# A graph-attention layer: a_sa as one row spread by two matmuls, and a new order of the opening

### What is the reference?

```python
# x: 2048 x 256; adj: 2048 x 2048; W_sa, W_gcnb: 256 x 256; a_sa, Wa, Wb: 1 x 512
attn_a = sigmoid(concat([adj @ x, x], 1) @ Wa.T + ba)
attn_b = sigmoid(concat([adj @ x, x], 1) @ Wb.T + bb)
h = x @ W_sa
s_left, s_right = h @ a_sa[0, :256], h @ a_sa[0, 256:]
e = where(adj != 0, exp(-leaky_relu(s_left[:, None] + s_right[None, :], 0.01)), 0)
x_a = (e / (sum(e, 1) + 1e-5)) @ h
x_b = adj @ (x @ W_gcnb) + b_gcnb
out = layernorm(x + sigmoid(attn_a * x_a + attn_b * x_b))
```

### What does the change do?

The row a_sa (1 x 512) was broadcast by DMA to 128 partitions, 256 KB, on SyncE's queue. Now it is loaded as one row on ScalarE's queue, VectorE splits it into a rounded part and a rest, and TensorE spreads both over the partitions by two matmuls with a row of ones into the bank `acc_g[0]`, from where VectorE's products read it. The rows of the gates move from SyncE's queue to ScalarE's, behind W_gcnb and ahead of a_sa and W_sa. VectorE rounds W_gcnb after the row of a and the gate columns, no longer ahead of them, and the score columns ahead of the splits of x tiles 2 and 3. On TensorE the fillers become 12, 1 and 1, the gate rows are transposed ahead of x tile 0, the transposes of tiles 2 to 5 move up, tile 2's first pass waits until the products with a_sa are done, and the passes of W_sa's rest come last in a tile's projection, for tiles 0 and 1 after both tiles' other passes. GpSimd's rest of W_sa waits for the rounded score columns.

```diff
--- before.py
+++ after.py
@@ -32,7 +32,7 @@
     FIRST = PRO
     HEAD = 4
     LAST = TILES - 1
-    WARM = (14, 2, 1)
+    WARM = (12, 1, 1)
     PAIRS = TILES // 2
 
 
@@ -89,7 +89,10 @@
         e_lo = sb("e_lo", [P, E, QB * P], F32R)
 
 
-        a_spread = expo[:, 1, 0:2].rearrange("p k i -> p (k i)")
+
+        a_row = expo[0:1, 1, 0:2].rearrange("p k i -> p (k i)")
+        a_hi, a_lo = e_lo[0:1, 0], e_lo[0:1, 1]
+        ones_row = e_hi[0:1, 1, 0:P]
         xT_hi = e_hi[:, 2:4].rearrange("p e (t d) -> p (e t) d", d=D)
         xT_lo = e_lo[:, 2:4].rearrange("p e (t d) -> p (e t) d", d=D)
         row = sb("row", [P, ROWS, D])
@@ -104,6 +107,8 @@
         acc_e = [psum(f"acc_e{i}") for i in range(2)]
         acc_g = [psum(f"acc_g{i}") for i in range(2)]
 
+        a_spread = acc_g[0]
+
 
 
         def bank_g(t):
@@ -116,6 +121,10 @@
         w_gcnb_in = sem("w_gcnb_in")
         gate_rows_in = sem("gate_rows_in")
         a_in = sem("a_in")
+        ones_ready = sem("ones_ready")
+        a_hi_ready = sem("a_hi_ready")
+        a_lo_ready = sem("a_lo_ready")
+        a_spread_ready = sem("a_spread_ready")
         biases_in = sem("biases_in")
         x_loaded = [sem(f"x_loaded{i}") for i in range(PAIRS)]
         adj_loaded = [sem(f"adj_loaded{i}") for i in range(ADJ_IN)]
@@ -216,11 +225,6 @@
         def _(sp):
 
             nc.sync.dma_start(x_in[:, 0], x_pairs[0]).then_inc(x_loaded[0], 16)
-            nc.sync.dma_start(gate_rows[0:2 * KC, :],
-                              Wa.rearrange("o (c p) -> (o c) p", p=P)).then_inc(gate_rows_in, 16)
-            nc.sync.dma_start(gate_rows[2 * KC:4 * KC, :],
-                              Wb.rearrange("o (c p) -> (o c) p", p=P)).then_inc(gate_rows_in, 16)
-            nc.sync.dma_start(a_spread, a_sa.partition_broadcast(P)).then_inc(a_in, 16)
             for n in range(1, PAIRS):
                 if n >= 2:
                     sp.wait_ge(x_loaded[n - 2], LOADED)
@@ -284,7 +288,7 @@
                                     w_hi[:, :, C_G:C_G + D].bitcast(F32), ALU.subtract).then_inc(w_gcnb_lo, 1)
 
             pool.wait_ge(w_sa_hi, 1)
-            pool.wait_ge(score_w, 2 * KC)
+            pool.wait_ge(small_hi, 2)
             nc.gpsimd.tensor_tensor(w_lo[:, :, 0:D], w_raw[:, :, 0:D], w_hi[:, :, 0:D].bitcast(F32),
                                     ALU.subtract).then_inc(w_sa_lo, 1)
 
@@ -338,7 +342,7 @@
 
             def rest_g(t):
                 pe.wait_ge(xT_lo_ready, t + 1)
-                multiply_hi(bank_g(t), xT_lo, t, C_G, G_COLS, False).then_inc(proj_g_done, 1)
+                multiply_hi(bank_g(t), xT_lo, t, C_G, G_COLS, False, True).then_inc(proj_g_done, 1)
 
             def project_e(t):
                 if t < 2:
@@ -351,23 +355,28 @@
                     pe.wait_ge(w_sa_hi, 1)
                     pe.wait_ge(small_hi, 2)
                 multiply_hi(bank_e(t), xT_hi, t, 0, E_COLS, True)
+                multiply_hi(bank_e(t), xT_lo, t, 0, E_COLS, False)
+                if t >= 2:
+                    rest_e(t)
+
+            def rest_e(t):
                 if t == 0:
                     pe.wait_ge(w_sa_lo, 1)
                     pe.wait_ge(score_w_lo, 1)
-                multiply_lo(bank_e(t), t, 0, E_COLS)
-                multiply_hi(bank_e(t), xT_lo, t, 0, E_COLS, False).then_inc(proj_e_done, 1)
-
-            def multiply_hi(ps, xt, t, col, cols, first):
+                multiply_lo(bank_e(t), t, 0, E_COLS, True).then_inc(proj_e_done, 1)
+
+            def multiply_hi(ps, xt, t, col, cols, first, end=False):
                 for k in range(KC):
                     last = nc.tensor.matmul(ps[:, 0:cols], xt[:, t % PRO, k * P:(k + 1) * P],
                                             w_hi[:, k, col:col + cols], start=(first and k == 0),
-                                            stop=(not first and k == KC - 1))
+                                            stop=(end and k == KC - 1))
                 return last
 
-            def multiply_lo(ps, t, col, cols):
+            def multiply_lo(ps, t, col, cols, end=False):
                 for k in range(KC):
-                    nc.tensor.matmul(ps[:, 0:cols], xT_hi[:, t % PRO, k * P:(k + 1) * P], w_lo[:, k, col:col + cols],
-                                     start=False, stop=False)
+                    last = nc.tensor.matmul(ps[:, 0:cols], xT_hi[:, t % PRO, k * P:(k + 1) * P],
+                                            w_lo[:, k, col:col + cols], start=False, stop=(end and k == KC - 1))
+                return last
 
             def keep_busy(count):
                 for _ in range(count):
@@ -376,30 +385,41 @@
             pe.wait_ge(warm_ready, 1)
             keep_busy(WARM[0])
             pe.wait_ge(ident_ready, 1)
-            transpose_x(0)
-            keep_busy(WARM[1])
             pe.wait_ge(gate_rows_in, 2 * LOADED)
             nc.tensor.transpose(tr[3][:, 0:4 * KC], gate_rows[:], ident[0:4 * KC, 0:4 * KC]).then_inc(gate_cols_tr, 1)
+            keep_busy(WARM[1])
+            transpose_x(0)
             transpose_x(1)
+            pe.wait_ge(ones_ready, 1)
+            pe.wait_ge(a_hi_ready, 1)
+            nc.tensor.matmul(a_spread[:, 0:2 * D], ones_row, a_hi, start=True, stop=False)
+            pe.wait_ge(a_lo_ready, 1)
+            nc.tensor.matmul(a_spread[:, 0:2 * D], ones_row, a_lo, start=False, stop=True).then_inc(a_spread_ready, 1)
             keep_busy(WARM[2])
             leading_g(0)
             leading_g(1)
             pe.wait_ge(gate_w_lo, 1)
+            transpose_x(2)
+            transpose_x(3)
             pe.wait_ge(w_gcnb_lo, 1)
             for t in range(2):
                 multiply_lo(bank_g(t), t, C_G, G_COLS)
-            transpose_x(2)
-            transpose_x(3)
             for t in range(2):
                 rest_g(t)
+            pe.wait_ge(score_w, 2 * KC)
             for t in range(2, HEAD):
                 leading_g(t)
                 multiply_lo(bank_g(t), t, C_G, G_COLS)
+            transpose_x(4)
+            transpose_x(5)
             for t in range(2, HEAD):
                 rest_g(t)
-            transpose_x(4)
-            transpose_x(5)
-            for t in range(HEAD):
+
+            for t in range(2):
+                project_e(t)
+            for t in range(2):
+                rest_e(t)
+            for t in range(2, HEAD):
                 project_e(t)
 
             def spread_sl(grp):
@@ -542,6 +562,11 @@
 
             nc.scalar.dma_start(w_raw[:, :, C_G:C_G + D],
                                 W_gcnb.rearrange("(k p) d -> p k d", p=P)).then_inc(w_gcnb_in, 16)
+            nc.scalar.dma_start(gate_rows[0:2 * KC, :],
+                                Wa.rearrange("o (c p) -> (o c) p", p=P)).then_inc(gate_rows_in, 16)
+            nc.scalar.dma_start(gate_rows[2 * KC:4 * KC, :],
+                                Wb.rearrange("o (c p) -> (o c) p", p=P)).then_inc(gate_rows_in, 16)
+            nc.scalar.dma_start(a_row, a_sa).then_inc(a_in, 16)
             nc.scalar.dma_start(w_raw[:, :, 0:D], W_sa.rearrange("(k p) d -> p k d", p=P)).then_inc(w_sa_in, 16)
             split_x(0)
             split_x(1)
@@ -686,15 +711,20 @@
                 take_h(t)
 
             nc.vector.memset(e_hi[:, 0, 0:2 * P].bitcast(F32), 0.0).then_inc(warm_ready, 1)
+            nc.vector.memset(ones_row.bitcast(F32), 1.0).then_inc(ones_ready, 1)
+            dve.wait_ge(a_in, LOADED)
+            nc.vector.tensor_copy(a_hi, a_row).then_inc(a_hi_ready, 1)
+            dve.wait_ge(a_hi_ready, 1)
+            nc.vector.tensor_tensor(a_lo, a_row, a_hi.bitcast(F32), ALU.subtract).then_inc(a_lo_ready, 1)
             gate_cols = tr[3][:, 0:4 * KC].rearrange("p (b o k) -> p k o b", b=2, o=2)
             gate_w_hi = w_hi[:, :, C_NBR:C_NBR + 4].rearrange("p k (o b) -> p k o b", o=2)
-            dve.wait_ge(w_gcnb_in, LOADED)
-            nc.vector.tensor_copy(w_hi[:, :, C_G:C_G + D], w_raw[:, :, C_G:C_G + D]).then_inc(w_gcnb_hi, 1)
             dve.wait_ge(gate_cols_tr, 1)
             nc.vector.tensor_copy(gate_w_hi, gate_cols).then_inc(small_hi, 1)
             dve.wait_ge(small_hi, 1)
             nc.vector.tensor_tensor(w_lo[:, :, C_NBR:C_NBR + 4].rearrange("p k (o b) -> p k o b", o=2),
                                     gate_cols, gate_w_hi.bitcast(F32), ALU.subtract).then_inc(gate_w_lo, 1)
+            dve.wait_ge(w_gcnb_in, LOADED)
+            nc.vector.tensor_copy(w_hi[:, :, C_G:C_G + D], w_raw[:, :, C_G:C_G + D]).then_inc(w_gcnb_hi, 1)
             for t in range(2):
                 split_x(t)
 
@@ -705,14 +735,14 @@
                     accum_out=w_raw[:, k, C_LR + side:C_LR + side + 1]).then_inc(score_w, 1)
 
             dve.wait_ge(w_sa_in, LOADED)
-            dve.wait_ge(a_in, LOADED)
+            dve.wait_ge(a_spread_ready, 1)
             for k in range(KC):
                 for side in range(2):
                     multiply_a(k, side)
+            dve.wait_ge(score_w, 2 * KC)
```

(3 more changed lines are left out.)

### What did one profiled run look like?

The page is one execution under the profiler, slowest core; times in us unless marked ns, Lnnn a source line. Parts: engine busy times, 40 slices in busy tenths (PEclk is TensorE's granted clock), DMA queues, the critical chain, the costliest instruction groups (busy, mean ns, idle before and its releaser), DMA issues.

```text
span 191.5 us, 4363 instructions
## 1 busy us (share of the span) xinstructions
PE 184.6 (96%) x1527; PEld 183.7 (96%) x1527; DVE 160.4 (84%) x460; ACT 141.3 (74%) x337; POOL 53.3 (28%) x75
## 2 busy tenths in 40 slices
PE   7999999999999999999999999999999999999980
PEld 7899999999999999999999999999999999999970
DVE  0898899799999999888898888888888989897653
ACT  2578989999978988787878787788787878642320
POOL 1530011011260614333333333333313131323131
PEclk9999999999999999999999999999999999999997
DMA  6779899999999795959697968575905000000100
GB/s 177 238 153 240 180 207 158 63 183 145 216 193 205 159 181 108 178 91 142 108 123 128 118 134 154 97 153 98 153 27 113 27 0 27 5 27 0 33 27 27
DMA packets 41398, 22.97 MB, mean 120 GB/s; under 512 B 34312, under 2 KB 39072, under 8 KB 41376
## 3 DMA queue, kind: packets, MB, share of 16 engines
q1 hardware_dynamic: 38352, 12.99, 35.7%
q0 software_dynamic: 2480, 9.18, 29.5%
q10 hardware_dynamic: 544, 0.52, 0.8%
HBM read 20.58 MB, written 2.11 MB: 118 GB/s over the span
## 4 chain that ended last, share of the span: by engine, by line
PE 96%; DVE 1%; POOLq 0%; issue 0%; ACT 0%; POOL 0%
PE acc_e L463 16%; PE acc_g L439 16%; PE acc_e L456 16%; PE acc_e L458 15%; PE acc_g L442 15%; PE acc_e L362 4%; PE acc_g L362 4%; PE acc_e L369 2%; PE tr L321 2%; PE acc_g L374 2%; PE acc_g L369 2%; PE tr L471 1%; PE acc_g L437 1%; PE tr L362 1%; POOLq L57 0%; DVE row L875 0%
## 5 line engine op out<-in xcount | busy, mean ns | idle before, releaser
L439 PE MATMUL acc_g<-y,adjT 128*128 128x260 f32 x256 | 64.3, 283 | 0.0
L456 PE MATMUL acc_e<-h,e_hi 128*128 128x258 f32 x256 | 62.3, 281 | 0.0
L458 PE MATMUL acc_e<-h,e_hi 128*128 128x256 f32 x240 | 60.0, 282 | 0.0
L442 PE MATMUL acc_g<-y,adjT 128*128 128x256 f32 x240 | 59.5, 280 | 0.0
L587 ACT CAST e_hi<-e_full 128x512 fp32r<-128x512 f32 x64 | 39.7, 620 | 26.5 <-PE acc_e L463 25.1
L569 ACT ACTIVATE expo<-sl_row,score_n 128x256 f32<-128x256 f32 x112 | 50.5, 499 | 0.1
L756 DVE TENSOR_TENSOR e_lo<-e_full,e_hi 128x512 fp32r<-128x512 f32 x64 | 44.0, 688 | 7.3 <-ACT e_hi L587 7.0
L439 PEld LDWEIGHTS acc_g<-y,adjT 128*128 128x128 f32 x256 | 48.2, 188 | 0.0
L456 PEld LDWEIGHTS acc_e<-h,e_hi 128*128 128x128 f32 x256 | 47.7, 190 | 0.0
L442 PEld LDWEIGHTS acc_g<-y,adjT 128*128 128x128 f32 x240 | 45.4, 189 | 0.0
L458 PEld LDWEIGHTS acc_e<-h,e_hi 128*128 128x128 f32 x240 | 45.1, 188 | 0.0
(11 more groups left out here) (96 smaller groups left out, 221.3 us busy)
## 6 DMA issues: line engine op xcount, KB each, us to landing
adj_in<-in_adj_dram POOLq DMA_DIRECT2D x16, 512.0 KB, 6.5
x_in<-in_x_dram SPq DMA_DIRECT2D x8, 256.0 KB, 4.1
out_dram<-row SPq DMA_DIRECT2D x16, 128.0 KB, 1.7
sl_row<-sl_dram POOLq DMA_DIRECT2D x1, 768.0 KB, 5.1
w_raw<-in_L_gnn_W_gcnb_dram ACTq DMA_DIRECT2D x1, 256.0 KB, 3.9
w_raw<-in_L_gnn_W_sa_dram ACTq DMA_DIRECT2D x1, 256.0 KB, 4.1
expo<-in_L_gnn_a_sa_dram SPq DMA_DIRECT2D x1, 256.0 KB, 4.3
adj_turned<-adj_in SPq DMA_TRANSPOSE x16, 5.7
```

Source lines behind the costliest of these rows:

```text
L439: last = nc.tensor.matmul(ps_g[:, 0:D + 4], blk, y[:, j, HI_PASS_G], start=(j == 0), stop=(j == TILES - 1))
L442: last = nc.tensor.matmul(ps_g[:, FEAT], blk, y[:, j, LO_PASS], start=False, stop=False, skip_group_check=True)
L456: nc.tensor.matmul(ps_e[:, 0:D + 2], blk, h[:, j, HI_PASS_E], start=(j == 0), stop=False)
L458: nc.tensor.matmul(ps_e[:, FEAT], blk, h[:, j, LO_PASS], start=False, stop=False, skip_group_check=True)
```

### How long did it take before?

| what | before |
|---|---|
| median of 3 runs | 193.79 us (193.46 to 193.84) |
| the profiled execution's own time | 193.32 us |
| span of its trace, first to last instruction | 191.5 us |
| TensorE matmul busy | 184.6 us (96%) |
| VectorE busy | 160.4 us (84%) |
| ScalarE busy | 141.3 us (74%) |
| GpSimd busy | 53.3 us (28%) |
| share of TensorE in the chain that ended last | 96% |

### What was expected?

TensorE was taken to bound the kernel; VectorE's longer chain would start W_sa's projections at 10.9 us against 10.21 us, losing 0.5 to 0.7 us. Forecast 194.5 us, range 193.6 to 195.7 us.

### What happened to the run time?

The edit cost 2.0% of the run time.

The change takes 197.54 us (197.33 to 197.75, median of 4 runs) against 193.62 us before: a ratio of 1.0202, with a 95% interval of 1.0182 to 1.0222. It is 3.9 us slower, outside the predicted range of 193.6 to 195.7 us.

The account below looks back on a forecast made before the run.

Parts of the forecast that it names:

- TensorE sets the end, and a delay in the opening is paid in full: Whole kernel: TensorE is 96% of the chain of waits, without gaps from its first projection pass, so early delay counts fully.
- Lighter transfers of a and W_sa buy little: Opening, between 5.88 and 10.21 us: nothing waited for W_sa or the broadcast row, so lighter loads save little.
- TensorE's order matters less than VectorE's: Opening: VectorE's order delays W_gcnb's cast to 6.54 us from 5.08 us; 0.5 to 0.7 us lost at W_sa's projections.
- VectorE's longer chain: Opening: row of a at 4.65 us, its rounding and rest, two gate steps, then W_gcnb's cast, ending at 6.54 us.
- The lower clock as a tail of up to 1.5 us: Opening: an idle TensorE could fall back to the lower clock, costing up to 1.5 us more; no separate chance given.
- Fewer fillers as work taken away: TensorE's opening: two fillers of 0.24 us each and one later removed, counted as work saved, against two added spreading matmuls.
- Nothing later gives the loss back: After W_sa's projections start: the 0.5 to 0.7 us lost in the opening stays lost to the end.
- The other side, with the small rows there near 3.6 us: Opening: small rows land a full us earlier, VectorE's chain ends near 5.5 us, kernel takes 193.4 us; faster had 0.13.

### Why was the prediction wrong?

The main cause: the change makes TensorE stand still for 1.1 us (4.11 to 5.25 us), because the transpose of the gate rows, which land at 5.1 us, now comes ahead of everything else it could do, behind 12 fillers in place of 14. The first x tiles were there by 4.33 us, but stood behind the gate rows in TensorE's order. After that stop all passes up to about 12.4 us run at 0.217 us in place of 0.12 us. With 20, 3 and 2 fillers in place of 12, 1 and 1, and nothing else changed, TensorE doesn't stand, every pass takes 0.12 us, and the kernel took 195.46 us in place of 197.54 us: 2.1 of the 3.9 us lost. Of what then remains, the trace of that run puts 0.5 us on the new order of the passes over W_sa's rest, and most of the other 1.4 us on a first transpose that starts behind 20 fillers (at 5.81 us, against 4.53 us before).

In all five kernels in which TensorE stood for 0.7 to 2.2 us between the opening fillers and its first real work, its passes then ran at half rate for a time; in the three in which it didn't stand, no such stretch is seen behind the opening fillers.

- **TensorE sets the end, and a delay in the opening is paid in full.** Right. The second stage starts 4.41 us later than before (37.36 against 32.95 us), and the span is 4.4 us longer.
- **Lighter transfers of a and W_sa buy little.** Right. No wait of TensorE for the broadcast row or for W_sa was there to remove.
- **TensorE's order matters less than VectorE's: the first pass over W_gcnb waits for VectorE's longer chain, and W_sa's projections start at 10.9 us.** This is the step that failed. The durations in the chain were right (0.41, 0.68, 0.15, 0.17 and 0.42 us), its start was not: the row of a, put at 4.65 us, was there at 5.33 us, so the cast of W_gcnb ended at 7.08 us and not at 6.54 us. But even that cast wasn't what the first pass waited for: it started at 8.32 us, because TensorE itself was late and slow with the transposes and the spreading. W_sa's projections started at 14.14 us. The sum priced every pass at the 0.12 us of the kernel before; they took 0.217 us. So the forecast of a slower kernel came true by another way than the one it was argued from.
- **The lower clock as a tail of up to 1.5 us.** The mechanism was named, as a margin and not as the likeliest case, and its price was too low. From the gate rows' transpose to the first pass over W_sa the change takes 8.89 us; with 20, 3 and 2 fillers, three more of them in that stretch, it takes 5.99 us. That is 2.9 us at the least; the later end of the 20 fillers (5.81 against 5.25 us) takes 0.56 us of the gain back.
- **Fewer fillers as work taken away.** The sign was wrong. The fillers are what brings the rate up in time: with 10 in place of 14 opening fillers in the kernel before, and nothing else changed, it took 194.52 us against 193.50 us for the kernel before in the same set of runs.
- **Nothing later gives the loss back.** Right, but something later added to it. Since both tiles 0 and 1 finish their W_sa projection last, at the end of eight shared passes and four of the rest, ScalarE and VectorE take the two results out one behind the other until 17.5 us, TensorE is idle for 0.4 us ahead of x tile 7's transposes, and the stretch up to the pass behind them is 0.5 us longer. The prediction didn't price this. With those passes back in each tile, beside the extra fillers, that stretch takes 3.42 us in place of 3.92 us, as in the kernel before; the time went from 195.46 to 195.01 us, within the spread of the runs.
- **The other side, with the small rows there near 3.6 us.** It didn't come about: the gate rows landed at 5.1 us, and with them and the row of a back on SyncE's queue at 5.0 us (197.91 us).

The Trainium skill, TensorE: Matmul & The Clock Gate, section "What's actually happening", says that "the default state is throttled, and activity releases the throttle". The trace of the change agrees: 0.217 us a pass after the stop, and 0.12 us once TensorE had worked without a break from 5.25 to 12.4 us.

What stays open: VectorE's longer chain was not run by itself. With 20, 3 and 2 fillers TensorE was busy up to its first pass over W_gcnb and not seen waiting for the cast. With 14, 1 and 1 fillers, the small rows on SyncE's queue and the old order of W_sa's passes, its second spreading matmul did wait for VectorE (0.26 us without a weight load), so the chain is not free. Of the 1.36 us by which the second stage still starts late with the extra fillers and the old order of W_sa's passes, the trace puts 0.94 us on the later end of the fillers and 0.31 us on the longer stretch behind them, the two spreading matmuls (0.65 us in that trace) among it; how much a better count of fillers, or x tile 0 ahead of the gate rows, would give back wasn't tried.

### What carries over to other kernels?

Fillers ahead of the first real matmul have to reach the landing of what that matmul waits for (5.1 us here, where 12 fillers end at 4.1 us and 20 at 5.8 us); count them against the landing in the trace, not as work to save. When an edit reorders the first work of TensorE, look for the moment at which its operand lands and ask whether the engine will stand: closing a stop of 1.1 us gave back 2.1 of 3.9 us here, more than any dependency behind it. Price the passes behind a possible stop at the lower rate as a case with a chance of its own.

### What did the runs show of the hardware that was not expected?

A stop can be followed by the low rate late, after the rate had risen. With 14 fillers and the gate rows on SyncE's queue TensorE stood for 0.7 us (4.37 to 5.05 us), worked at full rate at 5.57 us (four transposes in 0.44 us), at half rate from some 7.4 to 10.8 us (0.85 us for four transposes at 7.90 us), and at full rate again. Runs of that kernel came out at either 195.7 us or 197.4 to 197.7 us, and with the gate rows' move alone they spread from 195.2 to 197.2 us, where the kernel before stays within 0.5 us.

The profile's granted clock shows a fall in the middle of that run, 0.50 between 7.5 and 10.7 us, but not the low rate ahead of the first rise: in the change it reads 1.00 in the slow stretch as the kernel before does in the fast one (28 matmuls in 7.15 us against 51 in 6.25 us), and there the rate had to be read from the pieces of the chain.

Which queue carried the small rows hardly mattered in these single executions: the last gate row landed at 5.12 us on ScalarE's queue behind W_gcnb and at 4.99 us on SyncE's queue behind x. With the 256 KB broadcast of a in flight on SyncE's queue as well it landed at 6.12 us on ScalarE's; that the broadcast is the cause was not tested.
